# A cross-network recommender tower: fields transposed into PSUM, small tables picked first, weights loaded behind the indices, first moving blocks made by ScalarE

## The edit

The transposed fields of a half tile are written to a PSUM bank (`fields_ps`) and copied from there to `feat`; `diag` and one operand of the products are read from the bank. The picking of the small tables (`group_rows`, `choose`, `pick_rows`) comes before the W2 transposes on TensorE and between the W1 steps on VectorE. The tables are loaded first on SyncE's queue; W2 and W1 are loaded from ScalarE's queue once the indices are there. ScalarE clears four tiles that VectorE cleared, and makes both halves of tile 0's `diag` with four multiplications each. Four transposes of coefficients and the last two cross banks move behind the first moments of tile 0. `z` now has one bank for both halves, and the order of VectorE's additions and the PSUM banks change accordingly.

```diff
+        fields_ps = bank("fields_ps")
+        fields = fields_ps[:, 0:C * BL].rearrange("p (f b) -> p f b", f=C)
...
+        early_ps = [z_ps, fields_ps, *h_ps]
...
-                sp.dma_start(w2_nat, w2).then_inc(s_w2, 16)
-                sp.dma_start(w1_sb[:, :, :], w1).then_inc(s_w1, 16)
+                for j, f in enumerate(HOT):
+                    sp.dma_start(tab[0:TP, j, :], tables[f].rearrange("(p w) k -> p (w k)", p=TP)).then_inc(s_tab, 16)
...
         @block.scalar
         def _(act):
+            act.wait_ge(s_ids, 16)
+            act.dma_start(w2_nat, w2).then_inc(s_w2, 16)
+            act.dma_start(w1_sb[:, :, :], w1).then_inc(s_w1, 16)
+            for ap in (cross_l[:, :, :], bsum[:, :], mom_l[:, :, :], feat[:, 0, :, :, PAIRS:LIN]):
+                last = nc.scalar.memzero(ap)
+            last.then_inc(s_clear, 1)
...
+            def place_fields(c):
+                act.wait_ge(s_mask, 3)
+                act.wait_ge(s_placed, c + 1)
+                for q in range(QUADS):
+                    last = nc.scalar.mul(diag[:, 0, :, COL[c]:COL[c] + C, q], feat[:, 0, c, :, LIN:ROWS],
+                                         mask[:, q:q + 1])
+                last.then_inc(s_diag[c], CHUNKS)
...
+                if n == OWN_HALF - 1:
+                    place_fields(0)
+            copy_turned(0, FIRST)
+            place_fields(1)
...
     # VectorE, fields_of
+                if t == 0 and c == 0:
+                    dve.wait_ge(s_w2T, BANKS_W2T)
...
+                if c == 1 or t >= 1:
+                    if t >= 1:
+                        dve.wait_ge(s_diag[1 - c], CHUNKS * (t + c))
+                    dve.wait_ge(s_pairs[1 - c], CHUNKS * (t + c))
                 dve.wait_ge(s_rows[t][c], 16 * GOT[c])
                 for f0, f1 in RUNS[c]:
-                    last = nc.vector.transpose(feat[:, t % 2, c, :, LIN + f0:LIN + f1].rearrange("p b f -> p f b"),
+                    last = nc.vector.transpose(fields_ps[:, f0 * BL:f1 * BL],
                                                rows_sb[:, t, (c * C + f0) * K:(c * C + f1) * K])
                 last.then_inc(s_fieldsT, 1)
...
+                last = nc.vector.tensor_copy(feat[:, t % 2, c, :, LIN:ROWS], fields.rearrange("p f b -> p b f"))
...
     # diag_of
-                    feat[:, t % 2, c, bs, LIN:ROWS].unsqueeze(3).to_broadcast([P, CHUNK, C, QUADS]),
+                    fields[:, :, bs].rearrange("p f b -> p b f").unsqueeze(3).to_broadcast([P, CHUNK, C, QUADS]),
...
     # products_of
-                one = feat[:, t % 2, c, bs, LIN:ROWS]
-                two = bass.AP(one.tensor, one.offset, [list(one.ap[0]), [RS, CHUNK], [1, ND], [1, C]])
+                one = fields[:, :, bs].rearrange("p f b -> p b f")
+                at = feat[:, t % 2, c, bs, LIN:ROWS]
+                two = bass.AP(at.tensor, at.offset, [list(at.ap[0]), [RS, CHUNK], [1, ND], [1, C]])
...
     # features_of
                 for g in range(CHUNKS):
-                    diag_of(t, 0, g)
+                    if t >= 1:
+                        diag_of(t, 0, g)
                     products_of(t, 0, g)
-                    if t == 0:
-                        choose(g)
+                if t == 0:
+                    for n in range(OTHER_HALF):
+                        add_other(n)
                 fields_of(t, 1)
-                picked_of(t)
-                for g in range(CHUNKS):
-                    diag_of(t, 1, g)
+                if t == 0:
+                    for n in range(OTHER_HALF, 2 * OTHER_HALF):
+                        add_other(n)
+                else:
+                    for g in range(CHUNKS):
+                        diag_of(t, 1, g)
...
     # TensorE, moments
+                    if t == 0 and n < 2:
+                        other(2 * OTHER_HALF - 2 + n)
+                    if t == 0 and n == CHUNKS - 1:
+                        turn(FIRST, EARLY - 1)
                     if t == 0 and n == CHUNKS + 1:
-                        other(len(other_banks) - 1)
+                        turn(EARLY - 1, EARLY)
...
     # TensorE, order at the start
+            group_rows(0)
+            group_rows(1)
+            pick_rows(0)
+            group_rows(2)
+            pick_rows(1)
+            group_rows(3)
+            pick_rows(2)
+            turn_w2(0)
+            turn_w2(1)
+            pick_rows(3)
+            for n in range(2, BANKS_W2T):
+                turn_w2(n)
             for n in range(OWN_HALF):
                 own(n)
-            for k in range(OWN_HALF):
+            for k in range(OTHER_HALF):
+                other(k)
                 own(OWN_HALF + k)
-                if k < OTHER_HALF:
-                    other(k)
...
+            own(2 * OWN_HALF - 2)
+            own(2 * OWN_HALF - 1)
+            for n in range(OTHER_HALF, 2 * OTHER_HALF - 2):
                 other(n)
+            turn(0, FIRST)
```

More of the change, by code:

```diff
@@ L138, in dlrm_cin_tower @@
         ring = [ring_ps[:, n * 512:(n + 1) * 512] for n in range(2 * SLOTS)]
-        z_ps = [bank(f"z{n + 1}_ps") for n in range(2)]
+        z_ps = bank("z_ps")
+        fields_ps = bank("fields_ps")
+        fields = fields_ps[:, 0:C * BL].rearrange("p (f b) -> p f b", f=C)
         h_ps = [bank(f"h{n}_ps") for n in range(HALVES)]
@@ L154, in h2_at, with z_at, y_at @@
             return h_ps[1][:, m * P:(m + 1) * P] if t < LAST else ring[m][:, 0:P]
-        y_ps = z_ps[0][0:1, P:2 * P]
+        def z_at(t, n):
+            if t == LAST and n == 0:
+                return ring[2][:, 0:P]
+            return z_ps[:, n * P:(n + 1) * P]
+        def y_at(t):
+            return h_ps[1][0:1, 2 * P:3 * P] if t < LAST else ring[3][0:1, 0:P]
         s_ids = sem("s_ids")
@@ L188, in dlrm_cin_tower @@
         s_gap = sem("s_gap")
+        s_clear = sem("s_clear")
+        s_ones = sem("s_ones")
+        s_placed = sem("s_placed")
+        s_add = sem("s_add")
         s_lin = sem("s_lin")
@@ L222, in dlrm_cin_tower @@
         OTHER_HALF = len(other_banks) // 2
-        other_ps = [*h_ps, *h_ps, h_ps[0], h_ps[1], h_ps[0], *z_ps, h_ps[1]]
-        assert len(own_banks) == 14 and len(other_banks) == len(other_ps)
+        other_ps = [*h_ps, z_ps]
+        assert len(own_banks) == 14 and HALVES == 2
         flat = lambda ap: ap.rearrange("r l h -> r (l h)")
@@ L367, in copy_z @@
                     act.wait_ge(s_h1_pe, MID1 * t)
-                act.wait_ge(s_z1_pe if n == 0 else s_z_pe, t + 1)
-                nc.scalar.activation(z_sb[:, n, :], z_ps[n][:, 0:P], ACT.Identity,
+                act.wait_ge(s_z1_pe if n == 0 and t == LAST else s_z_pe, t + 1)
+                nc.scalar.activation(z_sb[:, n, :], z_at(t, n), ACT.Identity,
                                      bias=bias_z[:, n:n + 1]).then_inc(s_z, 1)
@@ L381, in copy_picked, with copy_w2T @@
                 act.wait_ge(s_picked_pe, j + 1)
-                nc.scalar.copy(picked[:, j].rearrange("p t b -> p (t b)"), z_ps[j % 2][:, 0:P]).then_inc(s_picked, 1)
+                nc.scalar.copy(picked[:, j].rearrange("p t b -> p (t b)"), ring[j][:, 0:P]).then_inc(s_picked, 1)
+            def copy_w2T(n):
+                f0, f1 = n * PER_BANK, min((n + 1) * PER_BANK, FIELDS)
+                act.wait_ge(s_w2T_pe, n + 1)
+                nc.scalar.copy(w2T[:, f0:f1, :].rearrange("m l h -> m (l h)"),
+                               early_ps[n % 4][:, 0:(f1 - f0) * P]).then_inc(s_w2T, 1)
+            def place_fields(c):
[5 more added lines that the diff above has]
+                last.then_inc(s_diag[c], CHUNKS)
             def relu1(t, halves):
@@ L409, in copy_y @@
                 nc.scalar.copy(y_sb[:, t].rearrange("a (q b) -> a b q", q=QUADS),
-                               y_ps.rearrange("a (b q) -> a b q", q=QUADS)).then_inc(s_y, 1)
+                               y_at(t).rearrange("a (b q) -> a b q", q=QUADS)).then_inc(s_y, 1)
             for j in range(NH):
                 act.wait_ge(s_lo_pe, j + 1)
[L414 to L419, removed]
+                nc.scalar.copy(low[:, j, :], early_ps[j][:, :]).then_inc(s_low, 1)
+            copy_picked(0)
+            copy_picked(1)
+            copy_picked(2)
+            copy_w2T(0)
+            copy_w2T(1)
+            copy_picked(3)
+            for n in range(2, BANKS_W2T):
+                copy_w2T(n)
             for n, fs in enumerate(own_banks):
@@ L448, in _ @@
                     copy_moments(t, n)
+                    if t == 0 and n == CHUNKS - 1:
+                        copy_turned(FIRST, EARLY - 1)
+                    if t == 0 and n == CHUNKS + 1:
+                        copy_turned(EARLY - 1, EARLY)
                     if t >= 1 and n == 0:
@@ L510, in _, with choose @@
                 last.then_inc(s_hot, 1)
+            def choose(j):
+                dve.wait_ge(s_group_pe, j + 1)
+                dve.wait_ge(s_low, j + 1)
+                if j >= 2:
+                    dve.wait_ge(s_picked_pe, j - 1)
```

(100 more changed lines are left out.)

58 lines of the change are left out of this document (21 added, 37 removed).

## The computation

```python
e = stack([tbl_f[ids[:, f]] for f in range(26)], axis=1)       # (512, 26, 32)
x1 = einsum('bik,bjk,hij->bhk', e,  e, W1) + b1[None, :, None]  # W1 (128, 26, 26)
x2 = einsum('bik,bjk,hij->bhk', x1, e, W2) + b2[None, :, None]  # W2 (128, 128, 26)
z = sum(concatenate([x1, x2], axis=1), axis=-1)                 # (512, 256)
h = maximum(concatenate([z, dense_ctx], axis=1) @ W_top1 + b_top1, 0)   # 272 x 512
h = maximum(h @ W_top2 + b_top2, 0)                                     # 512 x 256
y = h @ W_top3                                                          # (512, 1)
```

## Where the time went without the edit

| | |
|---|---|
| median of 3 runs | 163.49 us (163.29 to 163.79) |
| profiled execution, time | 163.24 us |
| profiled execution, span | 161.4 us |
| TensorE matmul busy | 153.0 us (95%) |
| VectorE busy | 89.0 us (55%) |
| ScalarE busy | 72.4 us (45%) |
| GpSimd busy | 93.1 us (58%) |
| granted TensorE clock | 1.00 throughout |
| HBM read | 5.18 MB |

### Profiler output for the unedited kernel

How to read it: one execution, slowest core, us unless ns; L and a number is a source line. 1 busy time by engine, 2 the same in 40 slices (tenths; PEclk the granted TensorE clock), 3 DMA queues, 4 the chain that set the end, 5 groups by cost and what they waited for, 6 DMA issues and landing times.

```text
span 161.4 us, 3358 instructions
## 1 busy us (share of the span) xinstructions
PE 153.0 (95%) x1324; PEld 143.0 (89%) x1324; DVE 89.0 (55%) x276; ACT 72.4 (45%) x162; POOL 93.1 (58%) x95
## 2 busy tenths in 40 slices
PE   6779999899999999699999999999999999999994
PEld 5669986359999999589999999999999999999992
DVE  5994378997988999992069069002934920000000
ACT  3557522333368927023579003357900345790022
POOL 4778777787878777787777778777772000000000
PEclk9999999999999999999999999999999999999999
DMA  5969311001001111000111100110110000000000
GB/s 115 393 118 266 87 14 14 10 8 19 11 12 16 14 14 16 12 12 12 17 12 12 16 12 12 15 14 12 12 16 8 0 4 0 0 4 0 0 0 1
DMA packets 6362, 5.38 MB, mean 33 GB/s; under 512 B 3398, under 2 KB 5818, under 8 KB 6220
## 3 DMA queue, kind: packets, MB, share of 16 engines
q1 hardware_dynamic: 3532, 3.74, 7.8%
q0 software_dynamic: 2816, 1.45, 7.0%
HBM read 5.18 MB, written 0.00 MB: 32 GB/s over the span
## 4 chain that ended last, share of the span: by engine, by line
PE 73%; DVE 21%; issue 2%; DMA 1%; ACT 0%; DVEq 0%
PE ring_ps L820 29%; PE z_ps L847 19%; PE h_ps L889 5%; DVE stack L687 5%; DVE coef L660 4%; PE h_ps L901 3%; DVE mom L508 3%; PE ring_ps L733 3%; PE h_ps L884 3%; DVE feat L604 3%; PE z_ps L764 2%; PE h_ps L749 2%; DVE diag L590 2%; DVE feat L565 2%; PE ring_ps L798 1%
## 5 line engine op out<-in xcount | busy, mean ns | idle before, releaser
L329 POOL DMA_INDIRECT rows_sb<-in_tbl_dram,ids_sb x88 | 92.3, 1048 | 28.1 <-issue 26.5
L820 PE MATMUL ring_ps<-diag,feat 128*109 128x108 f32 x512 | 51.6, 260 | 1.7 <-DVE diag L590 1.7
L820 PEld LDWEIGHTS ring_ps<-diag,feat 128*109 128x109 f32 x512 | 50.4, 176 | 2.5 <-issue 2.5
L604 DVE TENSOR_TENSOR feat<-feat 128x728 f32<-128x728 f32 x32 | 28.3, 911 | 0.4
L346 ACT COPY mom<-ring_ps 109x448 f32<-109x448 f32 x32 | 17.0, 532 | 22.4 <-PE ring_ps L820 22.2
L847 PE MATMUL z_ps<-mom,coef_x 91*128 91x128 f32 x208 | 23.9, 276 | 0.0
L565 DVE STREAM_TRANSPOSE feat<-rows_sb 128x416 f32<-128x416 f32 (+2 forms) x12 | 7.3, 643 | 29.8 <-DMA rows_sb<-in_tbl_dram,ids_sb 29.7
L847 PEld LDWEIGHTS z_ps<-mom,coef_x 91*128 91x128 f32 x208 | 23.5, 192 | 0.0
L590 DVE TENSOR_TENSOR diag<-feat,mask 128x416 f32<-128x416 f32 x32 | 17.8, 587 | 0.1
L347 ACT COPY mom<-ring_ps 64x416 f32<-64x416 f32 x32 | 15.9, 498 | 0.2
L369 ACT ACTIVATE z_sb<-z_ps,bias_z 128x128 f32<-128x128 f32 x8 | 2.9, 367 | 25.5 <-PE z_ps L847 25.4
(11 more groups left out here) (104 smaller groups left out, 146.4 us busy)
## 6 DMA issues: line engine op xcount, KB each, us to landing
feat<-in_L_rec_W_dram SPq DMA_DIRECT2D x1, 1664.0 KB, 6.9
rows_sb<-in_tbl_dram,ids_sb POOLq DMA_INDIRECT x88, 2.4
wt<-in_W_top_dram SPq DMA_DIRECT2D x2, 512.0 KB
diag<-in_tbl_dram SPq DMA_DIRECT2D x4, 125.0 KB
w_sb<-in_L_rec_W_dram SPq DMA_DIRECT2D x1, 338.0 KB
ids_sb<-in_ids_dram SPq DMA_DIRECT2D x1, 52.0 KB, 2.2
bias_in<-in_L_rec_b_dram SPq DMA_DIRECT2D x2, 0.5 KB
dense_sb<-in_dense_ctx_dram SPq DMA_DIRECT2D x1, 32.0 KB, 10.0
```

The lines of the kernel that those rows point to most:

```text
L329: nc.gpsimd.indirect_dma_start(rows_sb[:, t, f * K:(f + 1) * K], None, tables[f], bass.IndirectOffsetOnAxis(ap=ids_sb[:, t, f:f + 1], axis ...
L604: nc.vector.tensor_tensor(dst, one.unsqueeze(2).to_broadcast([P, CHUNK, ND, C]), two, ALU.mult).then_inc(s_pairs[c], 1)
L820: last = nc.tensor.matmul(into[0:ROWS, b, 0:COLS * QUADS], feat[:, t % 2, c, s, 0:ROWS], diag[:, t % 2, s].rearrange("p l q -> p (l q)"), ...
```

## Measured

Slower: a run takes 7.4% more time than it did.

| | before | after |
|---|---|---|
| median | 163.64 us (4 runs) | 175.62 us (4 runs, 174.97 to 177.27) |
| profiled execution, time and span | 163.24 and 161.4 us | 177.27 and 175.1 us |
| ratio after to before | | 1.0743 (95% interval 1.0658 to 1.0828) |

The kernel is 12 us slower.

The account below looks back on a forecast made before the run. TensorE replaces VectorE as limit before tile 1, which starts at 37.6 + 26.4 + 2.9 = 66.9 us instead of 68.8; gathers must follow. 163.5 - 1.9 = 161.6, given as 161.8 us for ScalarE waits, range 160.0 to 164.6.

Parts of the forecast that it names:

- the picking of the small tables: TensorE at startup: picking moves ahead of the weight transposes, where TensorE waited for data anyway; no separate size given.
- weights loaded behind the tables delay the coefficients: Startup loads: the weaker way to a slower kernel, with no size; slower in all had chance 0.22.
- ScalarE's blocks: Before tile 0's moments: these begin once its second half is gathered, placed and masked, at 37.6 us instead of 40.8.
- waits at ScalarE: Small waits at the now fuller ScalarE: they raise the forecast from 161.6 to 161.8 us.
- 4.3 us off VectorE: Tile 0: eight block makings leave VectorE, 2.14 us for four; VectorE should reach tile 1 some 4 us sooner.
- its 1.65 us wait: First moments matmul of tile 1: TensorE waits 1.65 us for VectorE's moving blocks; VectorE should stop being the limit.
- The moved transposes and cross bank: TensorE: four transposes and one more cross bank move behind the start of tile 0's moments, about 2.9 us.
- The gathers sped up: Gathers beside products and blocks reading PSUM should speed up by some microseconds, so tile 3 doesn't hold the gain back.
- the feared way to slower: Tiles 0 and 1: PSUM reads make products cost 1.3 us, not 0.85; VectorE +7 us, about 166; slower overall 0.22.

## Review

### Why the prediction was wrong

It said 161.8 us, 1.9 us faster; measured were 175.62 us against 163.64, 12 us slower, far outside the range of 160.0 to 164.6.

**The step that failed: the picking of the small tables "moves ahead of the weight transposes, where it waited for data anyway".** This took it for granted that the tables would be there, and put no landing time into the sum. The wait that it counted on was small: in the kernel before TensorE waited 1.9 us in all ahead of and between those transposes, for VectorE. The tables were used at 16.25 us. TensorE waited 9.9 us for them in its order of work, with everything else behind, and the first W1 matmuls that make the coefficients began at 31.7 us instead of 12.8. That is the main cause of the slowdown, together with the loads that made the tables late. In the kernel before, the tables were needed only at 25.3 us, so nobody noticed when they came; the estimate should have asked what in the startup had slack and lost it.

Four runs bound it. With W2 and W1 issued behind the tables on the same queue, at the same time of 2.8 us, the tables landed at 9.0 us and the kernel took 170.26 us, 5.4 us less. With only the loads of the change in the kernel before, that kernel took 169.76 us, 5.9 us more: there TensorE waited 8.8 us for W2 instead. And with W2 first, in the loads and on TensorE, but the picking still ahead of the coefficients, it took 172.25 us: the tables came at 16.0 us and held TensorE 4.4 us. With the loads on one queue and VectorE making tile 0's blocks, the picking still first, tile 0's moments began at 42.78 us, only 1.8 us later than in the kernel before. So the landing times cost most: the startup loads arrive at some 300 GB/s over some 12 us, and whichever of tables and weights comes last holds TensorE in this order, as late weights did in the old one. The prediction had named a part of this as a weaker way to slower, "weights loaded behind the tables delay the coefficients", but gave it no price; the run with the loads alone puts it at 5.9 us.

The Trainium skill, "DMA: Bandwidth & Descriptors", section "Queues, rings and completion order", says that each transfer engine goes round robin between its queue rows, a packet at a time. The trace agrees: behind the same issue times, four tables of 125 KB landed at 16.25 us (at 14.14 in another execution with the same loads) beside W2 on a second queue and at 9.0 and 10.2 us ahead of it on the same one, while W2 took 11.0 to 12.4 us either way.

**Left out: TensorE's clock.** The prediction took matmuls at the lengths of the kernel before, where the granted clock was 1.00 throughout. After the 9.9 us wait its mean was 0.60 from 16.25 to 24.0 us (the lower of its two levels, 1.2 GHz, for most of it) and the eight grouping matmuls took 6.77 us; with TensorE kept busy by extra matmuls they took 3.60. After the wait of 4.2 us on ScalarE the first sixteen moment matmuls took 3.24 us against 1.75 us. These two add some 4.7 us to the chain. Behind a wait of only 0.72 us, with VectorE making the blocks, the same sixteen took 1.75 us. The Trainium skill's "TensorE: Matmul & The Clock Gate", section "What's actually happening", gives half rate as the idle state; both low stretches here follow an idle stretch.

**Mis-sized: ScalarE's blocks.** The sum let tile 0's moments start at 37.6 us, once the second half was "placed and masked", with no duration for the masking. The four multiplications lasted 3.46 us, and the first moments need all four, since each writes one of four interleaved columns for all samples; VectorE's first piece, an eighth of the work, was ready in 0.58 us. With VectorE making the blocks again the kernel took 170.66 us, 5.0 us less, of which the trace puts 4.3 us down to the blocks and their clock. For waits at ScalarE the sum allowed 0.2 us; TensorE waited 4.2 us there. The prediction counted the blocks only as 4.3 us off VectorE, which was not the limit any more.

**Right, but worth nothing here.** VectorE stopped being the limit ahead of tile 1: its 1.65 us wait is gone. The moved transposes and cross bank, given as 2.9 us, show as 3.0 us, and 0.8 us of waiting for a PSUM bank, in the kernel with all loads on one queue and VectorE making the blocks (30.1 us from tile 0's moments to tile 1, the wait ahead of it left out, instead of 26.2). The gathers sped up: beside products that read PSUM a gather takes 0.95 us, where beside products with both operands in SBUF it took up to 1.68, and the last rows are used at 114.6 us instead of 123.4. The Trainium skill's "SBUF — State Buffer", section "SBUF: two separate sides", has a VectorE operation with two SBUF inputs and a GpSimd operation that reads SBUF, as the gather reads its indices, hold a shared port pair one at a time; these durations are in line with it. And the feared way to slower, that reading PSUM one element per hop makes a product cost 1.3 us, did not happen: a product takes 906 ns against 911 before. The kernel got slower in another way than this one.

**What the sum of the repairs leaves.** Loads on one queue and blocks on VectorE together gave 167.42 us, 8.2 us below the change and still 3.9 us above the kernel before. By the trace 1.8 us of it lie before tile 0's moments and 2.5 us from there to tile 1. In the first part TensorE still waited 3.4 us for the tables, the eight grouping matmuls took 5.14 us instead of 3.60, and the second pick waited 1.3 us for VectorE, which the two biases, loaded behind W2 and W1, had held. How much of the first share is the late biases and how much the picking ahead of the coefficients was not separated, and the picking put back to its place, with the rest of the change kept, was not tried.

### What to carry to other kernels

When work moves earlier on an engine that runs in order, find the landing time of each of its inputs in the new order; data that nobody waited for has no landing time in the old trace, and its slack is what is being spent. A wait can cost more than its length on TensorE: behind the waits of 9.9 and 4.2 us here the next matmuls took nearly twice their time, at the lower clock. When a helper engine takes over a job, ask when its first usable piece is ready, not only how much the other engine is relieved.

### What the runs showed of the hardware

- A second queue did not make W2 come sooner: 1.66 MB took 11.0 to 12.5 us on ScalarE's queue beside the tables, 11.1 and 12.4 us behind them on SyncE's queue, and 6.9 and 7.0 us when it went first. In the 10 us in which TensorE waited, the 16 transfer engines were full at 303 GB/s.
- Reading 32-bit elements from PSUM at a stride of 32 elements cost VectorE nothing in the products (906 ns against 911 with both operands in SBUF) and in the blocks (578 ns against 587), and the transpose into PSUM was faster (421 ns on average against 643, which wrote with a stride).
- A ScalarE multiplication of 128x416 elements written with a stride of four elements took 1.04 us, where its copies of 64x416 elements out of PSUM took 0.50 us.
- The kernel before repeats within 0.6% (163.29 to 164.24 us), the kernel after within 1.3% (174.97 to 177.27); the landing of the tables at 14.1 us in one kernel and 16.25 in another with the same loads shows one source of that spread.
